# Eight parked row sums kept in SBUF instead of DRAM, with two tile places fewer, in a graph-normalised product with layer norm

**Trace summary.** One profiled execution on the slowest core, in us unless ns is written; L12 is line 12 of the kernel. 1 busy time (PEld: TensorE's weight loads), 2 busy tenths in 40 slices (PEclk: granted clock), 3 DMA queues, 4 the chain that ended last, 5 costly groups with the idle time before them and its releaser, 6 DMA issues. The chain is left out here.

```text
span 945.5 us, 9112 instructions
## 1 busy us (share of the span) xinstructions
PE 806.0 (85%) x3200; PEld 584.7 (62%) x3200; DVE 777.8 (82%) x629; ACT 539.3 (57%) x616; POOL 76.8 (8%) x38
## 2 busy tenths in 40 slices
PE   0034666788998989999999999999999999999995
PEld 0022223334455657767687878878888788888873
DVE  5987667583965868668898999989998999999996
ACT  0000000001059596947787877577777688888886
POOL 0000000000000100001010101010100102222222
PEclk9986879799999999999999999999999999999998
DMA  8999999999999999999999999999997899999941
GB/s 358 420 423 419 422 420 422 420 422 420 420 413 386 421 408 422 417 420 422 420 420 422 417 421 422 421 421 420 396 386 282 324 421 414 419 416 418 418 194 56
DMA packets 61100, 373.57 MB, mean 395 GB/s; under 512 B 6784, under 2 KB 7168, under 8 KB 19200
## 3 DMA queue, kind: packets, MB, share of 16 engines
q1 hardware_dynamic: 52416, 357.65, 91.8%
q10 hardware_dynamic: 8640, 15.34, 4.4%
HBM read 365.36 MB, written 7.60 MB: 394 GB/s over the span
## 5 line engine op out<-in xcount | busy, mean ns | idle before, releaser
L505 DVE TENSOR_TENSOR tile_lo<-tile,tile_hi 128x2048 fp32r<-128x2048 f32 x190 | 430.3, 2287 | 58.0 <-ACT tile_hi L640 56.5
L640 ACT ACTIVATE tile_hi<-tile 128x2048 fp32r<-128x2048 f32 x190 | 358.1, 1911 | 94.7 <-DMA tile<-adj_t 33.8
L811 PE MATMUL acc<-tile_hi,factors 128*128 128x512 f32 x832 | 330.2, 397 | 8.8 <-ACT tile_hi L640 7.1
L812 PE MATMUL acc<-tile_hi,factors 128*128 128x512 f32 x832 | 324.7, 390 | 0.0
L816 PE MATMUL acc<-tile_lo,factors 128*128 128x512 f32 x760 | 206.1, 393 | 4.2 <-DVE tile_lo L505 3.9
L811 PEld LDWEIGHTS acc<-tile_hi,factors 128*128 128x128 f32 x832 | 156.6, 188 | 46.5 <-issue 12.9
L812 PEld LDWEIGHTS acc<-tile_hi,factors 128*128 128x128 f32 x832 | 156.6, 188 | 32.6 <-issue 1.2
L816 PEld LDWEIGHTS acc<-tile_lo,factors 128*128 128x128 f32 x760 | 142.0, 188 | 39.6 <-DVE tile_lo L505 10.3
L441 DVE TENSOR_TENSOR sums<-sums,tile 128x2048 f32<-128x2048 f32 x65 | 149.0, 2292 | 5.1 <-DMA tile<-adj_t 3.5
L799 PE MATMUL acc<-tile,scaled 128*128 128x512 f32 x232 | 110.4, 625 | 25.7 <-DMA tile<-adj_t 25.7
L614 ACT ACTIVATE scaled<-turned 128x508 f32<-128x508 f32 x16 | 9.5, 593 | 158.3 <-PE turned L767 158.3
(11 more groups left out here) (62 smaller groups left out, 409.0 us busy)
## 6 DMA issues: line engine op xcount, KB each, us to landing
tile<-adj_t SPq DMA_DIRECT2D x274, 1024.0 KB, 14.7
tile_by_factors<-adj_t SPq DMA_DIRECT2D x29, 1024.0 KB, 16.9
tile<-adj SPq DMA_DIRECT2D x16, 1024.0 KB, 14.5
tile_by_hi<-adj_t SPq DMA_DIRECT2D x8, 1024.0 KB, 24.6
tile<-adj SPq DMA_DIRECT2D x12, 512.0 KB, 5.4
xt_in<-x_t SPq DMA_DIRECT2D x16, 256.0 KB, 16.6
xt_in<-parked ACTq DMA_DIRECT2D x13, 256.0 KB, 9.9
tile<-adj SPq DMA_DIRECT2D x4, 768.0 KB, 11.7
```

The lines of the kernel that those rows point to most:

```text
L505: nc.vector.tensor_tensor(tile_lo[slot_of[t, j]][:, :], tile(t, j), tile_hi[hi_of[n]][:, :].bitcast(f32), ALU.subtract).then_inc(lo_ready, 1)
L640: nc.scalar.activation(tile_hi[hi_of[n]][:, :], tile(t, j), ACT.Copy).then_inc(hi_ready, 1)
L811: nc.tensor.matmul(bank, lo, moving, start=(first and k == 0), stop=False, skip_group_check=again)
L812: mm = nc.tensor.matmul(bank, hi, moving, start=False, stop=False, skip_group_check=again)
```

**Timings so far.**

| what | value |
|---|---|
| device time, median of 3 (lowest to highest) | 948.48 us (947.38 to 948.67) |
| the profiled execution: its device time, its span | 947.31 us, 945.5 us |
| TensorE matmul, busy | 806.0 us (85%) |
| VectorE, busy | 777.8 us (82%) |
| ScalarE, busy | 539.3 us (57%) |
| DMA, bytes and mean rate | 373.57 MB, 395 GB/s |
| starts of the copies (L657) of row blocks 0 to 7 | 241.51, 304.63, 352.80, 353.83, 391.31, 461.45, 505.65, 506.68 us |

**Task.**

```python
# x: 8192 x 128, adj: 8192 x 8192, both float32
deg = jnp.sum(adj, axis=1)
d = deg ** (-0.5)
d = jnp.where(jnp.isinf(d), 0.0, d)
adj_norm = d[:, None] * adj * d[None, :]
out = adj_norm @ (x @ weight) + bias
y = x + out
m = jnp.mean(y, axis=-1, keepdims=True)
v = jnp.var(y, axis=-1, keepdims=True)
return (y - m) / jnp.sqrt(v + 1e-5)
```

**Modification.** The parked sums of row blocks 0 to 7 go by ScalarE into eight SBUF buffers of 128x512 (2 KB a partition each, 16 KB in all) and stay there; VectorE adds them from there when the second sum is done. They are neither stored to DRAM nor loaded. Row blocks 8 to 12 are parked in DRAM as before. The room comes from `OWN`, 15 to 13: two places of 8 KB for tiles fewer throughout. The orders of products, sums and row blocks are the same; which place each tile gets, and so which use each load waits for, is worked out anew by the same program.

```diff
-    OWN = 15
+    OWN = 13
...
+    KEPT = range(0, 8)
...
+    away_no = {r: n for n, r in enumerate([r for what, r, _ in order if what == "park" and r not in KEPT])}
+    back_no = {t: n for n, t in enumerate([t for t in range(NT, TURNS) if row_of(t) not in KEPT])}
...
+        kept = sb("kept", [P, len(KEPT), TILE])
...
         def wait_parked(eng):
             for b in range(2):
-                eng.wait_ge(park_stored[b], 16 * ((FIRST_DONE + 1 - b) // 2))
+                eng.wait_ge(park_stored[b], 16 * ((len(away_no) + 1 - b) // 2))
...
                 wait_product(dve, *last_of[t])
                 dve.wait_ge(turned_back, e)
-                dve.wait_ge(park_loaded, 16 * (t - NT + 1))
-                nc.vector.tensor_tensor(whole_t[:, :], acc[t % BANKS][:, :], park_in[:, :], ALU.add
+                if row_of(t) in KEPT:
+                    dve.wait_ge(park_ready, park_no[row_of(t)] + 1)
+                    first_part = kept[:, row_of(t) - KEPT[0]]
+                else:
+                    dve.wait_ge(park_loaded, 16 * (back_no[t] + 1))
+                    first_part = park_in[:, :]
+                nc.vector.tensor_tensor(whole_t[:, :], acc[t % BANKS][:, :], first_part, ALU.add
                                         ).then_inc(whole_ready, 1)
...
                 wait_product(act, *last_of[r])
-                b, before = park_no[r] % 2, park_no[r] // 2
+                if r in KEPT:
+                    nc.scalar.activation(kept[:, r - KEPT[0]], acc[r % BANKS][:, :], ACT.Copy).then_inc(park_ready, 1)
+                    return
+                b, before = away_no[r] % 2, away_no[r] // 2
...
             def load_parked(t):
+                if row_of(t) in KEPT:
+                    return
                 if t == NT:
                     wait_parked(act)
```

**Effect.** New time over old: 1.0062, so slower.

The changed kernel takes 953.57 us (median of 4, 952.52 to 955.06) against 948.58 us before (947.38 to 948.68): ratio 1.0062, 95% interval 1.0049 to 1.0076, so it is 5.0 us slower. The profiled execution took 954.06 us, its span is 952.3 us.

The account below looks back on a forecast made before the run. DMA was taken to bound the kernel up to about 520 us, and TensorE's matmuls from 600 us nearly to the end. Plus 6 us for lost places, minus 3.5 for stores, gave about 2.5 us slower: 951 us, between 944 and 960.

Parts of the forecast that it names:

- The stores, 3 to 4 us gained: Eight stores after copies at 241.5 to 506.7 us, DMA-bound: at most 5 us off, about 3 to 4 reaching the end.
- The loads, worth nothing because TensorE is full: Eight loads at 756.8 us and later, where TensorE's matmuls set the end: leaving them out was worth 0.
- The early dips, 6 us lost: DMA-bound stretch up to about 520 us: two tile places fewer deepen DMA dips, costing plus 6 us.
- the two known ones: DMA dips at 280 to 290 and 330 to 340 us: each can grow by up to 5 us, taken as 3.
- a hidden one: Dips around 200 and 415 us, hidden by tiles loaded ahead, may open; no size given.
- Late in the kernel the places are not short: Late in the kernel TensorE is full and DMA has stalls to spare, so no loss was counted for fewer places.
- the sum of 2.5 us slower: Whole kernel: plus 6 us for places, minus 3.5 for stores, giving about 2.5 us slower, 951 us.

**Why the direction was right and the size was not.**

**Main cause.** The change gives up two tile places of 8 KB and saves sixteen transfers of 256 KB. With two places fewer alone the kernel took 12.2 us longer (960.7 us), without the sixteen transfers alone it took 8.4 us less (940.2 us), and the change, which does both, came out 5.0 us slower (953.6 us). Of these 5.0 us the larger part, 3.3 to 3.8, hangs on one tile: with fewer places the plan gave the place of a rounding buffer of the last step to a tile that was used one product later, and at 740 us TensorE stood for 3.6 us instead of 1.7, with slower matmuls behind the gap. With that place free in good time in both kernels they are 1.2 to 1.7 us apart, which is hardly more than their scatter: without this event the lost places and the saved transfers nearly cancel.

**The stores, 3 to 4 us gained: right in kind, at the low end.** The forecast took 0.62 us of DMA time a store and let nearly all but the last two count. In the trace without the sixteen transfers the lead was 4.0 us when TensorE became full, and it was kept. By medians all transfers gave 8.4 us and the loads alone 3.0, which leaves 5.4 us for the stores, good to some 2 us: about the whole 5 us of their DMA time.

**The loads, worth nothing because TensorE is full: wrong.** With the loads alone left out the kernel took 945.4 us instead of 948.4. The forecast asked only for DMA time, and it was right there: DMA has room in the last 40 us (52 GB/s at 910 to 920 us in the kernel before). What the loads cost is a wait. ScalarE issues each of them, and may do so only when VectorE has added the one before, since all use one buffer; behind that stands ScalarE's next rounding. One such place in the kernel before: VectorE's addition, ScalarE's issue of the load, and its rounding behind them (of the 0.84 us idle, 0.33 are the issue itself).

```profile
911.97 0.68 DVE L516 TENSOR_TENSOR whole_t<-acc,xt_in 128x512 f32<-128x512 f32 x1
912.69 0.33 ACTq L684 DMA_DIRECT2D xt_in<-parked  x1
913.14 3.73 ACT L640 ACTIVATE tile_hi<-tile 128x2048 fp32r<-128x2048 f32 x2 [0.84 <-DVE whole_t L516]
```

Waits of ScalarE for the addition, 780 us to the end, in the kernel before and in the changed one:

```profile
ACT tile_hi L640 <- DVE whole_t L516: 9.7, 10, 1.0
```

```profile
ACT tile_hi L650 <- DVE whole_t L526: 4.2, 4, 1.2
```

And TensorE, which the page's slices showed at 9, was not full there (before, then changed):

```profile
910.00:920.00 10.00, 9.63 (x45) 7.67 (x44) 9.84 (x7) 8.67 (x16) 2.92 (x1) 1.00 0.15 52
920.00:930.00 10.00, 9.76 (x45) 7.77 (x44) 9.71 (x17) 9.15 (x16) 2.98 (x1) 1.00 0.12 28
```

```profile
910.00:920.00 10.00, 10.00 (x47) 8.32 (x46) 9.87 (x18) 9.50 (x16) 2.82 (x1) 1.00 0.90 366
920.00:930.00 10.00, 10.00 (x48) 8.28 (x46) 9.88 (x16) 9.22 (x15) 1.37 (x2) 1.00 0.08 28
```

That the gain comes from the loads is shown; that it comes by this wait is read from the rows, and no run took the wait away and kept the loads.

**The early dips, 6 us lost: the two known ones about right, a hidden one priced at nothing.** The forecast counted two known dips at 3 us each. With two places fewer and all transfers kept, 9 us (places missing up to 500 us only) and 11 us (missing throughout) were lost before 530 us. In those traces and in the changed kernel's the losses lie in the same three places. Where they were lost is an estimate from the traces: each stretch of 10 us in which DMA moved r GB/s counts as (422 - r)/422 of 10 us lost, and the sums are (us):

```
                 before   2 places   2 places fewer   changed   without the
                          fewer      up to 500 us               16 transfers
180 to 260 us      0.2      3.4           3.2            2.8         0.3
260 to 320 us      2.6      6.1           5.1            5.7         2.3
320 to 360 us      0.9      5.2           4.5            4.7         1.0
20 to 530 us       4.8     16.0          14.0           14.7         5.0
```

The totals account for the lags. Two places fewer lost 11.2 us more than the kernel before, and TensorE was 11.1 us late at 525 us; missing up to 500 us only, 9.2 against 9.1. The changed kernel lost 9.9 more and saved 5.0 with its stores, which makes 4.9 against a lag of 5.2. The two known dips (the middle rows) grew by 3.5 and 4.3 us, or 3.1 and 3.8 in the changed kernel, where the forecast had 3 each. What it missed is the first row: DMA had not fallen there in the kernel before (424 GB/s at 190 to 200 us), now it did (336 in the changed kernel), for 2.6 to 3.2 us. The forecast said that a hidden dip might open around 200 us and gave it no price.

**Late in the kernel the places are not short: true, but something was lost there all the same.** 3.8 us were lost at 740 us. It was not the number of places but which one a buffer inherited. The gap follows the tile that had the place last: none in the three traces where that tile was done several products ahead, 1.7 us in the three where it was tile (13, 14), 3.6 us in the two where it was (14, 14). Each gap costs more than its length. Against the traces without it, 1.7 us of gap cost 3.5 us, and 3.6 us of gap cost 6.2 (two places fewer alone) and 7.2 (the changed kernel). In every case 1.6 to 1.9 us of that are the full-width matmuls behind the gap, some eight of which start 0.43 us apart instead of 0.23. With the longer gap 0.8 us go just before it, while the low parts come late, and in the changed kernel 0.8 more because its one-column matmuls ran slower too.

So the sum of 2.5 us slower met a measured 5.0 with terms that were off in both directions: the places by 6.2 us in all (12.2 with what they did at 740 us, against 6), the transfers by 4.9 (8.4 against 3.5). These two errors pull against each other, so it was luck that the sum came out nearer than its terms. 12.2 less 8.4 is 3.8 us and not 5.0; the intervals of the three ratios, some 1.3 to 2.4 us either way, cover the rest.

**What to carry to other kernels.**

- Room on chip spent on saving transfers is paid in load-ahead. Price both sides by one run each, one with the places alone taken away and one with the transfers alone left out: here 12.2 us against 8.4 us, where reading the visible dips gave 6 against 3.5. A dip that the places had covered, and that no trace of the kernel before could show, cost nearly as much as one of the visible ones.
- When buffers are given out by a greedy plan, changing their number changes who inherits which. Look at the tile whose use ends just before a buffer changes its purpose: here one tile moved, at the same number of buffers, gave 6.2 us back.
- A transfer can cost more than its bytes: eight loads behind 756 us, where TensorE's slices read 9 and at the end DMA had room, cost 3.0 us. Look at what the issuing engine must wait for before it issues; here the rows point at the one landing buffer.

**What the runs showed of the hardware.**

The granted clock fell behind a gap of TensorE of only 1.7 us. What came behind that gap was eight matmuls of one column each; the clock was 0.67 of full speed on average over the next 5 us, with 17 matmuls started instead of 24. After a gap of 3.6 us it was 0.50 for the 6 us behind it in the changed kernel, and 0.72 in the kernel with only two places fewer. The longer gap did not cost more slow full-width matmuls than the short one: they lost 1.6 us behind 1.7 us of gap, and 1.6 and 1.9 us behind 3.6 us. In the kernels without the gap, with the same one-column matmuls, the clock stayed at 1.00.
